# Linear attention between two sign layers: products of a pair issued one pair later, shorter score tiles, and a new order of the pair loop

**Trace summary.** One profiled execution on the slowest core, in us unless ns is written; L12 is line 12 of the kernel. 1 busy time (PEld: TensorE's weight loads), 2 busy tenths in 40 slices (PEclk: granted clock), 3 DMA queues, 4 the chain that ended last, 5 costly groups with the idle time before them and its releaser, 6 DMA issues.

```text
span 579.4 us, 19339 instructions
## 1 busy us (share of the span) xinstructions
PE 544.9 (94%) x8557; PEld 466.8 (81%) x8557; DVE 371.5 (64%) x1053; ACT 314.5 (54%) x619; POOL 78.8 (14%) x125
## 2 busy tenths in 40 slices
PE   2799999999999999999999999999999999999976
PEld 1588889887897879878898878978788788988865
DVE  3679755956578654967559574695648773484832
ACT  3565564755547653674726646475544756366322
POOL 2403000300013000310004000030002200010021
PEclk9999999999999999999999999999999999999987
DMA  6000000001000010000100010000100000000000
GB/s 204 18 3 3 6 16 2 3 1 38 3 2 2 2 38 2 3 1 3 38 2 2 1 39 2 3 2 2 38 1 3 2 2 21 2 2 2 21 0 19
DMA packets 11427, 8.12 MB, mean 14 GB/s; under 512 B 976, under 2 KB 10832, under 8 KB 11344
## 3 DMA queue, kind: packets, MB, share of 16 engines
q1 hardware_dynamic: 7104, 4.79, 2.8%
q10 hardware_dynamic: 4240, 2.10, 1.2%
HBM read 4.79 MB, written 2.10 MB: 12 GB/s over the span
## 4 chain that ended last, share of the span: by engine, by line
PE 83%; ACT 7%; DVE 6%; DMA 1%; issue 1%; SPq 1%; POOL 0%; POOLq 0%; DVEq 0%
PE avs L527 11%; PE sc L500 10%; PE pr_k L408 10%; PE mx L377 9%; PE pr_q L408 7%; PE ks L461 5%; PE sc L408 4%; PE mx L399 4%; PE avs L408 4%; PE ks L482 3%; PE avs L517 3%; PE pr_k L468 3%; PE mx L357 3%; PE mx L364 2%; DVE probs L905 2%; PE mx L388 2%
## 5 line engine op out<-in xcount | busy, mean ns | idle before, releaser
L905 DVE TENSOR_TENSOR probs<-sc,causal 128x512 f32<-128x512 f32 x128 | 82.4, 685 | 12.5 <-PE sc L500 11.7
L889 DVE SCALAR_TENSOR_TENSOR kT<-e_k,r_k 128x512 f32<-128x512 f32 x64 | 46.6, 729 | 65.8 <-ACT r_k L726 65.6
L763 ACT ACTIVATE oT<-ks 128x512 f32<-128x512 f32 x63 | 37.8, 600 | 87.4 <-PE ks L461 87.4
L527 PEld LDWEIGHTS avs<-v_aug,probs 128*64 128x64 f32 x2048 | 65.5, 137 | 12.0 <-issue 9.4
L527 PE MATMUL avs<-v_aug,probs 128*64 128x65 f32 x2048 | 74.5, 225 | 0.1
L500 PE MATMUL sc<-qT,kT 64*64 64x128 f32 x2048 | 70.7, 275 | 0.0
L500 PEld LDWEIGHTS sc<-qT,kT 64*64 64x64 f32 x2048 | 55.2, 132 | 13.4 <-issue 10.0
L725 ACT ACTIVATE e_k<-pr_k 128x512 f32<-128x512 f32 x64 | 38.3, 598 | 33.1 <-PE pr_k L408 32.4
L377 PE MATMUL mx<-wo_sb,oT 128*128 128x128 f32 x448 | 52.3, 275 | 0.0
L377 PEld LDWEIGHTS mx<-wo_sb,oT 128*128 128x128 f32 x448 | 51.7, 192 | 0.6
L889 DVE SCALAR_TENSOR_TENSOR qT<-e_q,r_q 128x512 f32<-128x512 f32 x64 | 43.8, 685 | 6.3 <-ACT r_q L731 6.3
(11 more groups left out here) (180 smaller groups left out, 1053.3 us busy)
## 6 DMA issues: line engine op xcount, KB each, us to landing
x_in<-in_L_attn_x ACTq DMA_DIRECT2D x7, 256.0 KB, 2.9
out<-x SPq DMA_DIRECT2D x7, 256.0 KB, 2.3
w_raw<-in_L_attn_Wv SPq DMA_DIRECT2D x1, 512.0 KB, 3.9
w_raw<-in_L_attn_Wk SPq DMA_DIRECT2D x1, 512.0 KB, 5.5
w_raw<-in_L_attn_Wq SPq DMA_DIRECT2D x1, 512.0 KB, 6.4
wo_sb<-in_L_attn_Wo SPq DMA_DIRECT2D x1, 512.0 KB, 7.4
x_in<-in_L_attn_x ACTq DMA_DIRECT2D x2, 128.0 KB, 3.5
geluT<-in_L_attn_Wf SPq DMA_DIRECT2D x1, 256.0 KB, 7.7
```

Of the source, the lines that this page charges most:

```text
L527: last = pe.matmul(av_rows[r, e, c, 0:HEAD + 1], probs[:, e, c, r], v_aug[:, c, p, e, 0:HEAD + 1], start=False, stop=(c == NC - 1), skip_g ...
L889: dve.scalar_tensor_tensor(to[:, p % 2, :], e[:], 1.0, r[:], ALU.min, ALU.add).then_inc(phi_set, 1)
L905: dve.tensor_tensor(probs[:, e, :, :], sc[e][:].rearrange("p (n t) -> p n t", t=P), causal[:].unsqueeze(1).to_broadcast([P, NC, P]), ALU.m ...
```

**Timings so far.**

| what | value |
|---|---|
| time, median of 3 runs | 581.48 us (579.05 to 582.04) |
| time of the profiled execution | 581.1 us |
| its span | 579.4 us |
| granted TensorE clock, mean of the span | 0.99 |
| PE (TensorE matmul) busy | 544.9 us, 94% |
| PEld (weight load) busy | 466.8 us, 81% |
| DVE (VectorE) busy | 371.5 us, 64% |
| ACT (ScalarE) busy | 314.5 us, 54% |
| POOL (GpSimd) busy | 78.8 us, 14% |

**Reference program.**

```python
def _L0_ffn_ref(x, weight):
    b_weight = jnp.sign(weight)
    return jnp.einsum('bsi,oi->bso', x, b_weight)

def _linear_attention(x, Wq, Wk, Wv, Wo):      # H, DH, DV = 16, 64, 64
    Q = _phi((x @ Wq).reshape(b, t, H, DH)).transpose(0, 2, 1, 3)   # _phi = elu + 1
    K = _phi((x @ Wk).reshape(b, t, H, DH)).transpose(0, 2, 1, 3)
    V = (x @ Wv).reshape(b, t, H, DV).transpose(0, 2, 1, 3)
    S = jnp.cumsum(jnp.einsum('bhti,bhtj->bhtij', K, V), axis=2)
    z = jnp.cumsum(K, axis=2)
    num = jnp.einsum('bhti,bhtij->bhtj', Q, S)
    den = jnp.maximum(jnp.einsum('bhti,bhti->bht', Q, z), EPS_DEN)[..., None]
    return (num / den).transpose(0, 2, 1, 3).reshape(b, t, H * DV) @ Wo

x = x + 0.5 * _L0_ffn_ref(_layernorm(x), ffn_weight)
a = _layernorm(x)
a = a + _linear_attention(_layernorm(a, ln1_g, ln1_b), Wq, Wk, Wv, Wo)
a = a + gelu(_layernorm(a, ln2_g, ln2_b) @ Wf1) @ Wf2
x = x + a
x = x + 0.5 * _L0_ffn_ref(_layernorm(x), ffn_weight)
```

**Change tried.**

- `scores`: from the second pair on, the half of the 64x64 tiles whose keys are the later half of a chunk take 64 query columns in place of 128. For that the tokens of odd chunks are loaded and stored with their halves swapped (three transfers in place of one), the mask gets a second pattern, and the masking is a minimum with 0 or the largest float in place of a product.
- `earlier_chunks` and `attend` of pair p-1 stand behind the scores of pair p. probs and state are doubled, kT and qT tripled.
- In each pair TensorE's order is: all 128x128 work (back or front parts, turn_k, projections, turn_out), then 64x64 (scores, earlier_chunks), then 128x64 (attend, keys_values). The lists of ScalarE and VectorE follow.
- The four gelus stand in two groups (0 and 1, 2 and 3), with exponentials between.
- `project_v` is spread between the batches with the last pair's remaining products; the start loads half of x ahead of the weights and has a semaphore for each weight; the rounded MLP and attention inputs are read straight from PSUM.

The core of the diff:

```diff
 
+        def token_parts(dram, sbuf, first, last):
+
+            d, s = dram.rearrange("(c p) d -> p c d", p=P), sbuf
+            even, odd = slice(first, last, 2), slice(first + 1, last, 2)
+            return [(d[:, even, :], s[:, even, :]),
+                    (d[0:HEAD, odd, :], s[HEAD:P, odd, :]),
+                    (d[HEAD:P, odd, :], s[0:HEAD, odd, :])]
...
-        kT = sb("kT", [P, 2, T])
-        qT = sb("qT", [P, 2, T])
+        kT = sb("kT", [P, 3, T])
+        qT = sb("qT", [P, 3, T])
         k_rows = sb("k_rows", [P, NC - 1, P])
         v_aug = sb("v_aug", [P, NC, NP, 2, AUG])
-        probs = sb("probs", [P, 2, NC, P])
-        state = sb("state", [P, NC - 1, AUG])
+        probs = sb("probs", [P, 2, 2, NC, P])
+        state = sb("state", [P, 2, NC - 1, AUG])
...
         def _(sp):
             sp.dma_start(ffn_w_sb[:], ffn_w).then_inc(ffn_w_loaded, 16)
-            sp.dma_start(w_raw[:, 2, :], Wv).then_inc(w_loaded, 16)
+            for dram, sbuf in X0_PARTS[3:]:
+                sp.dma_start(sbuf, dram).then_inc(x0_loaded, 16)
+            sp.dma_start(w_raw[:, 2, :], Wv).then_inc(w_loaded[0], 16)
+            sp.dma_start(w_raw[:, 1, :], Wk).then_inc(w_loaded[1], 16)
+            sp.dma_start(w_raw[:, 0, :], Wq).then_inc(w_loaded[2], 16)
...
 
                 sp.wait_ge(mx_drained, turn.mx("ffn2"))
-                sp.dma_start(out[turn.back].rearrange("(c p) d -> p c d", p=P),
-                             x2[:].rearrange("p (c d) -> p c d", c=NC)).then_inc(x3_stored, 16)
+                for dram, sbuf in token_parts(out[turn.back], x2[:].rearrange("p (c d) -> p c d", c=NC), 0, NC):
+                    sp.dma_start(dram, sbuf).then_inc(x3_stored, 16)
...
                 three_passes(pr_k[:], (1, slice(p * P, (p + 1) * P)), slice(0, T), True).then_inc(k_proj, 1)
 
             def project_q(b, p):
-                if not (isinstance(b, int) and b == 0 and p == 0):
-                    pe.wait_ge(q_phi, b * NP + p)
+                if b * NP + p > 0:
+                    pe.wait_ge(q_exp, b * NP + p)
                 three_passes(pr_q[:], (0, slice(p * P, (p + 1) * P)), slice(0, T), True).then_inc(q_proj, 1)
...
+            def project_v(b, i):
+
+                h, c = divmod(i, NC)
+                nb = len(v_banks)
+                if i >= nb:
+                    pe.wait_ge(v_copied, b * (NC * NV) + (i - nb + 1))
+                elif b > 0:
+                    if i < 2:
+                        pe.wait_ge(masked, b * (2 * NP) - 1 + i)
+                    else:
+                        pe.wait_ge(out_rows_set, b * NP)
+                three_passes(v_banks[i % nb], (2, slice(h * T, (h + 1) * T)),
+                             slice(c * P, (c + 1) * P), False).then_inc(v_filled, 1)
+
+            def first_products(b):
+
+                pe.wait_ge(w_lo_set, 1)
+                pe.wait_ge(head_xn_lo_set, 1)
+                pe.wait_ge(ones_set, 1)
+                project_v(b, 0)
+                pe.wait_ge(head_x_set, 2)
+                project_v(b, 1)
+                pe.wait_ge(head_xn_lo_set, 2)
+                pe.wait_ge(w_lo_set, 2)
+                project_k(b, 0)
+                project_v(b, 2)
+                pe.wait_ge(w_lo_set, 3)
+                project_q(b, 0)
+                project_v(b, 3)
+                turn_k(b, 0)
+                project_v(b, 4)
+                project_k(b, 1)
+                for i in range(5, NC * NV):
+                    project_v(b, i)
+                keys_values(b, 0)
+
+            def between_batches(b):
+
+                pe.wait_ge(xn_lo_set, b)
+                project_k(b, 0)
+                project_q(b, 0)
+                turn_out(b - 1, NP - 2)
+                earlier_chunks(b - 1, NP - 1)
+                attend(b - 1, NP - 1)
+                project_v(b, 0)
+                project_v(b, 1)
+                turn_k(b, 0)
+                project_v(b, 2)
+                project_v(b, 3)
+                turn_out(b - 1, NP - 1)
+                project_k(b, 1)
+                for i in range(4, NC * NV):
+                    project_v(b, i)
+                keys_values(b, 0)
 
             def turn_out(b, p):
 
-                if p == NP - 1:
+                if p >= NP - 2:
                     pe.wait_ge(oT_set, b * NP + p)
+                if p < NP - 1:
+                    pe.wait_ge(state_set, (b * NP + min(p + 2, NP - 1) + 1) * (NC - 2))
                 pe.wait_ge(out_rows_set, b * NP + (p + 1))
                 for c in range(NC):
...
             def keys_values(b, p):
                 pe.wait_ge(k_rows_set, b * NP + (p + 1))
                 if p % VP == 0:
                     pe.wait_ge(v_copied, b * (NC * NV) + (p // VP + 1) * NC)
-                if not (isinstance(b, int) and b == 0 and p < 2):
-
-                    pe.wait_ge(oT_set, b * NP + max(p - 1, 0))
+                if b * NP + p > 0:
+                    pe.wait_ge(state_set, (b * NP + p) * (NC - 2))
...
             def scores(b, p):
-                    t = slice(c * P, (c + 1) * P)
-                    for h in range(2):
+                    for h in ((0, 1), (1, 0))[c % 2]:
+                        t = queries_after(b, p, c, h)
                         s, to = slice(c * P + h * HEAD, c * P + (h + 1) * HEAD), slice(h * HEAD, (h + 1) * HEAD)
                         for e in range(2):
                             r = slice(e * HEAD, (e + 1) * HEAD)
-                            last = pe.matmul(sc[e][to, t], kT[r, p % 2, s], qT[r, p % 2, t], start=True, stop=True)
-                            if c == NC - 1 and h == 1:
+                            last = pe.matmul(sc[e][to, t], kT[r, p % 3, s], qT[r, p % 3, t], start=True, stop=True)
+                            if c == NC - 1 and h == 0:
...
+
+            def queries_after(b, p, c, h):
+
+                later = h == (c + 1) % 2
+                if p > 0 and later:
+                    return slice(c * P + h * HEAD, c * P + (h + 1) * HEAD)
+                return slice(c * P, (c + 1) * P)
 
...
             def iteration(turn):
                 b = turn.attn
-                if b > 0:
-                    pe.wait_ge(xn_lo_set, b)
-                project_v(turn)
+                if b == 0:
+                    first_products(b)
+                else:
+                    between_batches(b)
                 for p in range(NP):
-                    keys_values(b, p)
-                    if p == 5:
-                        back(turn, "gelu3")
-                    if p + 1 < NP:
-                        project_k(b, p + 1)
-                        project_q(b, p + 1)
-                    if p == 1:
-                        back(turn, "wo_rest")
+
+                    if p == 0:
+                        back(turn, "wo_0")
+                    elif p == 1:
+                        back(turn, "wo_2")
                     elif p == 2:
                         front(turn, "ffn1")
+                    elif p == 4:
+                        back(turn, "gelu1")
+                    elif p == 5:
+                        back(turn, "gelu3")
+                    elif p == 6:
+                        back(turn, "wf2_1")
+                    elif p == 7:
+                        back(turn, "ffn2_T")
+                    if p + 1 < NP:
+                        turn_k(b, p + 1)
+                        project_q(b, p + 1)
+                    if p + 2 < NP:
+                        project_k(b, p + 2)
+                    if p >= 2:
+                        turn_out(b, p - 2)
+                    if p == 0:
+                        back(turn, "wo_1")
+                    elif p == 1:
+                        front(turn, "ffn1_T")
+                    elif p == 2:
+                        back(turn, "mlp_T")
                     elif p == 3:
-                        back(turn, "mlp_T")
+                        back(turn, "gelu0")
                     elif p == 4:
-                        back(turn, "gelu0")
+                        back(turn, "gelu2")
                     elif p == 5:
-                        back(turn, "wf2")
+                        back(turn, "wf2_0")
                     elif p == 6:
                         front(turn, "xn_T")
                     elif p == 7:
                         back(turn, "ffn2")
+
                     scores(b, p)
-                    earlier_chunks(b, p)
                     if p > 0:
-                        turn_out(b, p - 1)
+                        earlier_chunks(b, p - 1)
+
+                        attend(b, p - 1)
                     if p + 1 < NP:
-                        turn_k(b, p + 1)
-                    if p == 0:
-                        back(turn, "wo_first")
-                    elif p == 1:
-                        front(turn, "ffn1_T")
-                    elif p == 4:
-                        back(turn, "gelu1")
-                    attend(b, p)
-                    if p == 4:
-                        back(turn, "gelu2")
```

(228 more changed lines are left out.)

127 lines of the change are left out of this document (44 added, 83 removed).

**Effect.** The kernel now needs 6.3% more time.

| | before | after |
|---|---|---|
| time, median | 580.85 us (4 runs) | 617.25 us (4 runs, 616.51 to 619.17) |
| ratio to before | | 1.0635 (95% interval 1.0596 to 1.0673) |
| span of the profiled execution | 579.4 us | 617.4 us |
| granted TensorE clock, mean | 0.99 | 0.958 |
| PE busy | 544.9 us | 545.9 us |

The changed kernel is 6.35% slower. TensorE shows as busy for nearly the same time, though part of it now runs at the low clock, and the span is 38 us longer.

The account below looks back on a forecast made before the run. TensorE was taken to bound the kernel: 581.5 us less 15.5 (score columns), 9.5 (tile-shape changes), 3 (hidden masks and states) and 2 (head), plus 6 for new waits, gave 557.5 us, range 545 to 573.

Parts of the forecast that it names:

- The sign: Whole kernel: 557.5 us predicted; chance of faster 0.92, same 0.03, slower 0.05.
- the term for new waits: Loop: score banks freed later by VectorE's masks and more table loads on ScalarE were to add 6 us.
- The 3 us of waits for masks and states that were to be hidden: Between head and tail: running a pair behind was to hide masks and states, saving 3 of 13.8 us idle.
- That TensorE bounds the kernel: Between head and tail: TensorE busy 527.0 of 540.8 us, so shortening its list was to shorten the kernel.
- short tiles: Scores: half of 32 records become 64 columns long, saving about 0.28 us a pair, 15.5 us in 56 pairs.
- Shape changes: Each pair's TensorE order: three changes of tile shape instead of four, 0.15 us each, saving 9.5 us in 64 pairs.
- The head: Kernel start: the wait for all weights, 6.4 us for the last, was to shorten by some 2 us.
- Table loads: ScalarE: two gelu groups bring more table loads, said to meet slack; counted within 6 us of added waits.
- The way to the other side: Behind attend: VectorE's 2.9 us could make TensorE wait 0.6 us in 64 pairs, giving 596 us; slower had chance 0.05.

**Why the prediction was wrong.**

**The sign.** The forecast was 557.5 us, 24 us less than before; the kernel took 617.25 us, ratio 1.0635 (1.0596 to 1.0673). The step that failed is the term for new waits: 6 us in all, with the risk laid on the scores of every pair, and nothing for the clock; the traces show 39.2 us of new idle time and 12.7 us lost to a low clock. The main cause is one hand-over from VectorE to TensorE, once a batch. TensorE's list puts the transposes for the last sign layer first in pair 7. VectorE's list puts the rows that they read behind a division, two states and two masks, and the division waits for TensorE's attend, which stands just ahead of those transposes. In the kernel before, these rows stood ahead of the division in VectorE's list. TensorE stands still for about 4.1 us, seven times (28.7 us against 5.3 us at the same place before), and after each of these waits the granted clock falls to half (0.50 from 577 to 582 us behind the last). With those rows normalised ahead of the division again, and nothing else changed, the kernel took 589.4 us: 27.8 of the 36.4 us came back. The same hand-over was already the longest wait of the loop in the kernel before (5.3 us of the 13.8 us idle), and the prediction did not look at it.

**What the sum left out.** The part between head and tail (from 19.2 us to 19.4 us ahead of the end) settles it, since the kernel with the rows normalised early runs the same TensorE list at a clock of 1.00:

| between head and tail | before | changed | changed, rows normalised early |
|---|---|---|---|
| length | 540.8 us | 578.8 us | 549.1 us |
| TensorE busy | 527.0 us | 525.8 us | 513.1 us |
| TensorE idle | 13.8 us | 53.0 us | 36.0 us |
| granted clock | 1.00 | 0.97 | 1.00 |

So the change removed 527.0 - 513.1 = 13.9 us of work, added 53.0 - 13.8 = 39.2 us of idle time and lost 525.8 - 513.1 = 12.7 us to the clock: together 38.0 us. The prediction gave 6 us for new waits, less 3 us hidden, and had no term for the clock. The 3 us of waits for masks and states that were to be hidden were not there: of the idle time before, 0.2 us ended with a state and none with a mask. Of the new idle time 23.4 us stand at the hand-over of the rows for the last sign layer, 4.8 us at the gelus (8.8 against 4.0 us), 4.2 us ahead of the MLP's transposes, where TensorE waits until VectorE has added the first sign layer's product to x; the rest is small.

**That TensorE bounds the kernel, and short tiles.** Right in mechanism. The scores of a pair take 0.81 us in the chain, where 1.03 us stood before; with full tiles put back the changed kernel took 628.6 us, 11.3 us more. The forecast of 15.5 us scaled the records by those of the 65-column products (15 ns) and so foretold 0.75 us for a pair.

**Shape changes.** The forecast took 9.5 us for one change of tile shape fewer in each pair, 0.15 us a change. The net was next to nothing: over the whole span TensorE's busy time fell from 544.9 to 533.4 us with the early rows (2.4 us of the 13.9 us above had only moved out of the middle part), and of these 11.5 us some 11 us are the tiles, by the run with full tiles. The price of a change was near the forecast: the pair's output transposes took 0.59 us behind 64x64 tiles and take 0.45 us inside the 128x128 block, and turning the keys, now first in the block behind 128x64 tiles, takes 0.48 us where it took 0.33 us. What the sum missed is a hand-over that the new order made. The keys' projection took 0.90 us behind 128x64 tiles, against 0.69 us for the queries' inside the block, and still takes 0.85 us in the middle of the block, where its weights wait for ScalarE's copy of the turned keys out of the same PSUM bank. Between the batches, where 1.8 us of other products stand between the turning and the projection, it takes 0.71 us. The view of waits for the weight loads of the changed kernel (PEld) has it:

```profile
PEld pr_k L431 <- ACT k_rows L815: 18.3, 49, 0.8
```

and the timeline shows one of the 49 (start us, us, engine and line, operation, idle time before it):

```profile
252.92 0.49 ACT L815 ACTIVATE k_rows<-pr_k 128x384 f32<-128x384 f32 x1 [0.24 <-PE pr_k L516]
...
253.46 0.19 PEld L431 LDWEIGHTS pr_k<-xn_hi,w_hi 128*128 128x128 f32 x1 [0.32 <-ACT k_rows L815]
253.46 0.51 PE L431 MATMUL pr_k<-xn_hi,w_hi 128*128 128x512 f32 x1
```

The copy ends at 253.41 us and the projection starts at 253.46 us. A view of PE alone counts this as busy. At 0.14 us in 49 places it is some 7 us, an estimate from these rows, which took back most of what the change of shape gave; no run took it out, so this split is read from the traces and not shown by an experiment. The Trainium skill, "TensorEngine Tiling (Array Packing)", Key Properties, says that a change of tiling mode drains TensorE; the 0.15 us here agree with it. With the output transposes moved between the 64x64 and the 128x64 products, one change more in a pair, the kernel with the early rows went from 589.4 to 659.7 us; that disturbed ScalarE's order and made waits of its own, so the price of a change rests on the chain alone.

**The head.** The forecast gave 2 us for a shorter wait for weights, and the traces bear it out. The first projection starts at 15.42 us in place of 18.93 us. TensorE then waits 2.0 us for the keys' feature map, so the scores of the first pair start at 30.53 us in place of 31.11 us, but with one turning and one projection of keys more behind them (0.48 and 0.85 us): some 1.9 us ahead.

**Table loads.** The forecast said that ScalarE has slack for the loads of the second gelu group. With relu in place of gelu, which loads no tables, the changed kernel gained 9.3 us and the kernel before 5.1 us; the second group costs about 4 us, which the 6 us for new waits would have held. The load itself shows in the changed kernel's timeline:

```profile
255.88 0.61 ACT L797 ACTIVATE r_k<-pr_k 128x512 f32<-128x512 f32 x1
...
256.51 1.28 ACT L790 ACT_TABLE_LOAD   x1
...
257.80 0.60 ACT L790 ACTIVATE geluT<-mx 128x512 f32<-128x512 f32 x1
```

The Trainium skill, "ScalarE: Activation LUTs", What ACT_TABLE_LOAD costs, states about 1283 ns for the load, which this trace agrees with, and a drain of about 1380 ns on top, which it does not show: relu ended at 256.49 us, the load took 1.28 us, and the gelu began at 257.80 us.

**The way to the other side.** The prediction named VectorE's longer list behind attend as the risk, with 2.9 us of work, and laid it on the scores of every pair (596 us). The amount was about right: at one of the long waits the division, the states and the masks run from 280.3 to 283.0 us, 2.7 us. The place was wrong: the scores wait for masks 1.0 us in the whole kernel, because other 128x128 work covers it in nearly every pair. The wait fell on the one consumer that stands first in a block of TensorE's list and last in VectorE's, behind 1.6 us more of row work (the low half of xn and the rows themselves).

**The clock.** With the long wait filled by products on constants, everything else in place, no low clock followed in any of the seven places, and the kernel took 607.7 us, 9.5 us less than without them though it does more. So the idle stretch brings the low clock. Shorter waits are not safe from it: in that same run 1.27 and 0.63 us of waiting, 0.7 us apart, were followed by a clock of 0.57 over 4 us, and so they were with all score tiles full, while the same two waits in the kernel with the early rows left it at 1.00. The Trainium skill, "TensorE: Matmul & The Clock Gate", Part 1, says that the array's clock is halved when TensorE has been idle and released by activity; the traces agree (0.54 for 3.7 us after the long wait, then 1.00).

**What is left open.** The kernel with the early rows is still 1.55% (1.37% to 1.72%) slower than before. Its 22 us of added idle time outweigh the 13.9 us of work saved; they are spread over the gelus, two short waits (at the transposes for the last sign layer and at the pair's output transposes), and the MLP's transposes. Of these only the gelu grouping was priced by a run. No experiment separated running a pair behind from the rest of the new order.

**What to carry to other kernels.**

When an engine's list is put in a new order, look for every consumer that stands first in a block of one engine while its producer stands last in a block of another; price the whole list between the moment that frees the producer and the hand-over, once for each such place, and not as an average over the loop. Look first at the longest wait that the trace of the kernel before already has. An idle stretch of TensorE of some microseconds can cost more than its length: here 28.7 us of waits at one place came with 12.7 us of lower clock. A duration read off a chain can hold a hand-over that the busy view doesn't show, so before a difference of 0.2 us is put down to one cause, look at the weight loads of the same instruction.

**What was not expected of the hardware.**

- A wait of 4.2 us was followed by a granted clock of 0.54 over 3.7 us, seven waits of this kind each by a low stretch; the same place with TensorE busy left it at 1.00. Waits of 1.27 and 0.63 us close together left the clock at 1.00 in the kernel with the early rows and were followed by 0.57 over 4 us in two others.
- Low clock didn't double everything. The eight products of the last sign layer took 1.91 us against 0.89 us, while the scores took 1.48 us against 0.81 us in a stretch at 0.50 (577 to 582 us, the last of the seven), and 0.93 us where the clock rose in them.
- A table load of 1.28 us stood between two activations with gaps of 0.02 and 0.01 us.
